# A two-layer sequence kernel: prefix in steps of 512 tokens, other order of the first loads

**Trace summary.** How to read it: one execution, slowest core, us unless ns; L and a number is a source line. 1 busy time by engine, 2 the same in 40 slices (tenths; PEclk the granted TensorE clock), 3 DMA queues, 4 the chain that set the end, 5 groups by cost and what they waited for, 6 DMA issues and landing times.

```text
span 452.1 us, 7250 instructions; the slowest of 8 cores (450.6 to 452.1 us)
## 1 busy us (share of the span) xinstructions
PE 431.5 (95%) x2284; PEld 207.9 (46%) x2284; DVE 292.7 (65%) x483; ACT 167.9 (37%) x182; POOL 211.2 (47%) x242
## 2 busy tenths in 40 slices
PE   6399999999999999997999999999999999999996
PEld 2365444544444444433445444444444444444443
DVE  0847655375556888985876756666666666764776
ACT  1686644454543733431415324032142141222240
POOL 0881101166566435683366553454553454656210
PEclk9599999999999999998999999999999999999999
DMA  7999921546564735340110211202124112111114
GB/s 203 226 213 192 223 94 49 146 150 146 208 163 164 237 97 184 129 122 25 49 57 37 94 49 47 93 14 83 46 93 141 46 49 93 41 55 54 41 48 186
DMA packets 15957, 49.58 MB, mean 110 GB/s; under 512 B 2202, under 2 KB 2202, under 8 KB 15920
## 3 DMA queue, kind: packets, MB, share of 16 engines
q1 hardware_dynamic: 9072, 31.51, 20.1%
q0 software_dynamic: 6272, 15.52, 15.6%
q10 hardware_dynamic: 576, 2.10, 1.7%
HBM read 47.32 MB, written 8.39 MB: 123 GB/s over the span
## 4 chain that ended last, share of the span: by engine, by line
PE 90%; DVE 3%; issue 2%; DMA 2%; ACT 2%; POOL 0%; DVEq 0%; SPq 0%; ACTq 0%; POOLq 0%
PE PS L359 56%; PE PS L488 13%; PE PS L508 12%; PE PS L327 3%; DMA XT<-x_pre 2%; PE PS L351 2%; PE PS L343 2%; PE PS L452 1%; ACT lnc L782 1%; PE PS L469 1%; ACT lnT L790 1%; DVE bn L585 0%; DVE bn L586 0%; DVE KP L735 0%; DVE X L684 0%
## 5 line engine op out<-in xcount | busy, mean ns | idle before, releaser
L359 PE MATMUL PS<-lnT,WV 128*128 128x512 bf16 x496 | 115.0, 379 | 0.3 <-DVE KP L735 0.3
L359 PE MATMUL PS<-lnT,WK 128*128 128x512 bf16 x496 | 115.1, 379 | 0.0
L816 ACT ACTIVATE TH<-PS 128x512 f32<-128x512 f32 x32 | 19.1, 598 | 167.1 <-PE PS L359 167.1
L359 PEld LDWEIGHTS PS<-lnT,WK 128*128 128x128 bf16 x496 | 47.7, 98 | 59.8 <-issue 3.8
L359 PEld LDWEIGHTS PS<-lnT,WV 128*128 128x128 bf16 x496 | 47.9, 98 | 55.7 <-issue 0.7
L359 PE MATMUL PS<-lnT,WR 128*128 128x512 bf16 x256 | 60.5, 379 | 0.0
L488 PE MATMUL PS<-WO,yT 128*128 128x512 bf16 x256 | 59.4, 386 | 0.1
L508 PE MATMUL PS<-WF,ln2T 128*128 128x512 bf16 x256 | 57.7, 379 | 0.0
L911 POOL TENSOR_TENSOR rs<-ve,kconst 128x1 f32<-128x1 f32 x32 | 19.7, 617 | 74.4 <-DVE ve L590 74.3
L782 ACT ACTIVATE lnc<-XT,nb,rs 128x1024 bf16<-128x1024 f32 x27 | 33.5, 1239 | 38.8 <-POOL nb L914 38.8
L934 POOL TENSOR_TENSOR SQ<-SQ,iota 128x512 f32<-128x512 f32 x28 | 45.8, 1637 | 4.0
(11 more groups left out here) (101 smaller groups left out, 483.0 us busy)
## 6 DMA issues: line engine op xcount, KB each, us to landing
XT<-x_own SPq DMA_DIRECT2D x18, 512.0 KB, 4.9
XR<-x_own SPq DMA_DIRECT2D x14, 512.0 KB, 3.3
out<-X SPq DMA_DIRECT2D x14, 512.0 KB, 2.7
XT<-x_pre SPq DMA_DIRECT2D x10, 512.0 KB, 8.9
X<-WfT POOLq DMA_DIRECT2D x8, 512.0 KB, 4.5
WK<-WkT POOLq DMA_DIRECT2D x8, 256.0 KB, 13.4
WV<-WvT POOLq DMA_DIRECT2D x8, 256.0 KB, 15.0
WR<-WrT POOLq DMA_DIRECT2D x8, 256.0 KB, 5.2
```

Source lines behind the costliest of these rows:

```text
L359: ins = e.matmul(psum, W[:, m * 1024 + kc * 128: m * 1024 + (kc + 1) * 128], lnT[:, o:o + 512], start=(kc == 0), stop=(kc == 7))
```

**Timings so far.**

| | before |
|---|---|
| time, median of 3 runs | 454.1 us (453.86 to 454.28) |
| the profiled execution's own time | 453.68 us |
| its span in the profile, slowest core | 452.1 us |
| PE busy | 431.5 us (95%) |
| DVE / ACT / POOL busy | 292.7 / 167.9 / 211.2 us |
| granted TensorE clock, mean | 0.985 |
| K products (128 x 512 output), mean | 379 ns x496 |
| V products, mean | 379 ns x496 |

**Task.**

```python
x = x + attn(layernorm(x)); out = x + ffn(layernorm(x))      # x [4, 4096, 1024] f32

attn(x):  r = sigmoid(x @ Wr.T); k = x @ Wk.T; v = x @ Wv.T   # weights 1024 x 1024
          scale = exp(t * log(sigmoid(decay)))                 # t = 0..4095, per feature
          state = cumsum(k * v / clip(scale, 1e-10), axis=t) * scale
          return rmsnorm(r * state, ln_w) @ Wo.T
ffn(h):   return h @ W.T + b + h @ (up_aux @ (lora_up @ (lora_down @ down_aux))).T
```

**Patch.**

- The prefix has 32 steps; step n computes K and V of tile n mod 8 for one quarter of 512 tokens. K banks are 0 and 1, V banks 2 and 3, transposes use 4 to 7; the decay factor, the product and the sum work on 512 columns.
- x chunks 0 and 1 are loaded as two halves of 64 tokens, one half from SyncE, one from ScalarE, in front of all else; then 2 (SyncE) and 3 (ScalarE). Chunks 4 to 7 are each asked for when K tile 1, 2, 3, 4 has landed.
- GpSimd asks for K tile 0 at its start and for all other K and V tiles between and right behind its work on chunks 0 to 3. Chunks 4 to 7 are taken up in the steps 1, 2, 4 and 5, chunks 8 to 23 in the steps from 8 on.
- VectorE copies the transposes of chunks 2 and 3, ScalarE all others.
- 28 products of zeros stand ahead of the first transpose, 5 more behind each of the first two. The first eight half projections take tiles 0 and 1 of quarter 0.

The core of the diff:

```diff
-NP, NO, NG = 16, 32, 16
+NP, NO, NG = 32, 32, 16
...
-                return d_x[c], 16
-            return d_x[(c - 8) % 3], 16 * ((c - 8) // 3 + 2)
+                return d_x[c], 32 if c < 2 else 16
+            k = (c - 8) % 3
+            return d_x[k], 16 * ((c - 8) // 3 + (3 if k < 2 else 2))
...
-            k = (1, 5, 3, 7)[c % 4] if c < 8 else 6 + c % 2 if c < 23 else 1
+            k = 4 + c % 4 if c < 8 else 4 + c % 2 if c < 23 else 1
...
+        norm_step = {4: 1, 5: 2, 6: 4, 7: 5}
+        for c in range(8, 24):
+            norm_step[c] = 8 + (c - 8) // 2 * 3 + c % 2
+        def norm_of(n):
+            return next((c for c in norm_step if norm_step[c] == n), None)
+        def turn_of(n):
+            return next((c for c in norm_step if norm_step[c] + 2 == n and c < 23), None)
+        def wait_turned(e, c):
+            if c in (2, 3):
+                e.wait_ge(v_ev, c - 1)
+            else:
+                e.wait_ge(a_ev, c + 1 if c < 2 else c - 1)
...
-                e.wait_ge(a_ap, c - 3 if c < 11 else c - 2)
+                e.wait_ge(a_ap, 8 if c < 11 else c - 2)
...
+            for c in range(2):
+                e.dma_start(out=x_tile(c)[0:64], in_=x_pre[c * 128:c * 128 + 64, :]
+                            ).then_inc(x_sem(c)[0], 16)
+            e.dma_start(out=ident[:], in_=id_h).then_inc(d_id, 16)
             e.dma_start(out=cst[:], in_=cst_h).then_inc(d_cst, 16)
-            x_load(0)
-            e.dma_start(out=ident[:], in_=id_h).then_inc(d_id, 16)
             x_load(2)
-            e.wait_ge(d_x[0], 16)
-            x_load(4)
-            e.wait_ge(d_x[2], 16)
-            x_load(6)
+            for c in range(4, 8):
+                e.wait_ge(d_wk[c - 3], 16)
+                x_load(c)
...
                                    lnT[:, o:o + 512], start=(kc == 0), stop=(kc == 7))
                 return ins
-            def k_bank(n):
-                return 2 * (n % 2)
-            def v_bank(n):
-                return 6 if n == 1 else 4
+            def zeros(count):
+                for _ in range(count):
+                    e.matmul(bank(7), warm[:, 0:128], warm[:], start=True, stop=True)
             e.wait_ge(v_kc, 3)
-            for _ in range(24):
-                e.matmul(bank(0), warm[:, 0:128], warm[:], start=True, stop=True)
+            zeros(28)
             turn(0)
+            zeros(5)
             turn(1)
+            zeros(5)
             turn(2)
-            e.wait_ge(a_ev, 2)
+            wait_turned(e, 1)
             e.wait_ge(d_wk[0], 16)
             proj_half(bank(0), WK, 0, 0, 0)
             e.wait_ge(d_wv[0], 16)
-            proj_half(bank(4), WV, 0, 0, 0)
+            proj_half(bank(2), WV, 0, 0, 0)
             turn(3)
-            turn(4)
-            e.wait_ge(a_ev, 4)
-            proj_half(bank(0), WK, 0, 0, 1)
-            proj_half(bank(4), WV, 0, 0, 1)
-            turn(5)
             e.wait_ge(d_wk[1], 16)
-            proj(bank(2), WK, 1, 0)
-            turn(6)
+            proj_half(bank(1), WK, 1, 0, 0)
             e.wait_ge(d_wv[1], 16)
-            proj(bank(6), WV, 1, 0)
-            turn(7)
-            e.wait_ge(a_ev, 6)
-            proj_half(bank(1), WK, 0, 1, 0)
-            proj_half(bank(5), WV, 0, 1, 0)
-            e.wait_ge(a_ev, 8)
-            proj_half(bank(1), WK, 0, 1, 1).then_inc(p_k, 1)
-            proj_half(bank(5), WV, 0, 1, 1).then_inc(p_v, 1)
-            proj(bank(3), WK, 1, 1).then_inc(p_k, 1)
-            proj(bank(7), WV, 1, 1).then_inc(p_v, 1)
+            proj_half(bank(3), WV, 1, 0, 0)
+            wait_turned(e, 3)
+            proj_half(bank(0), WK, 0, 0, 1).then_inc(p_k, 1)
+            proj_half(bank(2), WV, 0, 0, 1).then_inc(p_v, 1)
+            proj_half(bank(1), WK, 1, 0, 1).then_inc(p_k, 1)
+            proj_half(bank(3), WV, 1, 0, 1).then_inc(p_v, 1)
             for n in range(2, NP):
-                blk, m = n // 8, n % 8
+                q, m = n // 8, n % 8
                 if n < 8:
                     e.wait_ge(d_wk[m], 16)
-                if n == 8:
-                    block_ready(2)
+                elif m == 0:
+                    block_ready(q)
                 e.wait_ge(v_uk, n - 1)
-                proj(bank(k_bank(n)), WK, m, 2 * blk)
-                if n == 8:
-                    for c in turns_of(n):
-                        turn(c)
-                    e.wait_ge(v_uv, n)
-                    proj(bank(v_bank(n)), WV, m, 2 * blk)
-                    block_ready(3)
-                proj(bank(k_bank(n) + 1), WK, m, 2 * blk + 1).then_inc(p_k, 1)
+                proj(bank(n % 2), WK, m, q).then_inc(p_k, 1)
+                if turn_of(n) is not None:
+                    turn(turn_of(n))
                 if n < 8:
                     e.wait_ge(d_wv[m], 16)
-                if n != 8:
-                    for c in turns_of(n):
-                        turn(c)
-                    e.wait_ge(v_uv, 1 if n == 2 else n)
-                    proj(bank(v_bank(n)), WV, m, 2 * blk)
-                proj(bank(v_bank(n) + 1), WV, m, 2 * blk + 1).then_inc(p_v, 1)
+                e.wait_ge(v_uv, n - 1)
+                proj(bank(2 + n % 2), WV, m, q).then_inc(p_v, 1)
             def low_rank(k):
                 pair = 2 if k % 2 == 0 else 4
                 if k == 0:
-                    e.wait_ge(v_uk, 16)
+                    e.wait_ge(v_uv, NP)
                     e.wait_ge(d_lora, 64)
                 elif k == 1:
-                    e.wait_ge(v_uv, 16)
+                    wait_turned(e, 22)
                     e.wait_ge(v_m, 1)
                 elif k == 2:
                     e.wait_ge(v_m, 2)
...
-            for c in range(5, 8):
-                stats(c)
+            for c in (2, 3):
+                e.wait_ge(p_t, c + 1)
+                e.tensor_copy(lnT_chunk(c),
+                              turn_bank(c).rearrange("p (k t) -> p k t", k=8)
+                              ).then_inc(v_ev, 1)
...
+                if n >= 2:
+                    e.wait_ge(v_uv, n - 1)
+                e.scalar_tensor_tensor(kp_own(n), e_own(n), cE[:, m:m + 1],
+                                       bank(n % 2), ALU.min, ALU.mult
                                        ).then_inc(v_uk, 1)
-                stats(8 + n)
+                if n >= 8 and norm_of(n) is not None:
+                    stats(norm_of(n))
...
-                e.scalar_tensor_tensor(KP[:], KP[:], 1.0, bank(6 if n == 1 else 4, 2),
+                e.scalar_tensor_tensor(kp_own(n), kp_own(n), 1.0, bank(2 + n % 2),
                                        ALU.mult, ALU.mult,
                                        accum_out=acc[:, n:n + 1]).then_inc(v_uv, 1)
-            e.wait_ge(v_uv, 16)
+                if n < 8 and norm_of(n) is not None:
+                    stats(norm_of(n))
...
-            x_load(1)
-            x_load(3)
+            for c in range(2):
+                e.dma_start(out=x_tile(c)[64:128],
+                            in_=x_pre[c * 128 + 64:c * 128 + 128, :]
+                            ).then_inc(x_sem(c)[0], 16)
+            e.dma_start(out=x_tile(3)[:], in_=x_pre[3 * 128:4 * 128, :]
+                        ).then_inc(x_sem(3)[0], 16)
             e.wait_ge(v_kc, 1)
             e.activation(out=kc_[:, 1:2], in_=kc_[:, 0:1], func=AF.Exp
                          )
-            e.wait_ge(d_x[1], 16)
-            x_load(5)
             normalise(0)
-            for c in range(1, 8):
-                normalise(c)
-                if c == 1:
-                    x_load(7)
-                evacuate(c - 1)
-                if c == 2:
-                    e.wait_ge(d_cst, 16)
-                    e.activation(out=e8[:], in_=cst[:, 0:8], func=AF.Exp, scale=-1.0
-                                 ).then_inc(a_pro, 1)
-                if c == 5:
-                    e.wait_ge(v_pro, 3)
-                    e.activation(out=lnd[:], in_=dec[:], func=AF.Ln
-                                 ).then_inc(a_pro, 1)
-                    e.wait_ge(a_pro, 2)
-                    e.activation(out=cE[:], in_=lnd[:], func=AF.Exp, scale=2047.0,
-                                 bias=kc_[:, 0:1]).then_inc(a_pro, 1)
-            evacuate(7)
+            normalise(1)
+            evacuate(0)
...
             for n in range(NP):
-                for c in turns_of(n):
-                    evacuate(c)
+                if turn_of(n) is not None:
+                    evacuate(turn_of(n))
                 if n + 2 < NP:
                     decay_prefix(n + 2)
-                normalise(8 + n)
-            e.wait_ge(v_pro, 14)
+                if norm_of(n) is not None:
+                    normalise(norm_of(n))
...
-            e.wait_ge(d_x[0], 16)
             weights(WK, Wk_h, 0, d_wk)
+            e.iota(iota[:], pattern=[[1, 512]], base=0, channel_multiplier=0,
+                   allow_small_or_imprecise_dtypes=True).then_inc(g_init, 1)
+            e.wait_ge(d_x[0], 32)
             weights(WV, Wv_h, 0, d_wv)
```

(148 more changed lines are left out.)

**Effect.** New time over old: 1.0119, so slower.

The changed kernel takes 459.56 us (median of 5 runs, 458.66 to 461.15), the kernel before 454.28 us in the same comparison (453.86 to 454.83). The ratio is 1.0119, with a 95% interval of 1.0104 to 1.0135: slower by 5.3 us. The forecast was 448.8 us. Some executions of these kernels ran with the cores of one die at a lower granted clock and took 50 us and more longer; all times and ratios here are of the others.

A forecast was written before the change was run, and what follows sets the result against it. The prediction took TensorE to set the end, with only the beginning to gain: near 3 us, about 1.5 us and about 1.5 us, about 6 us, less some 0.7 us, giving 448.8 us, range 446 to 452 us.

The forecast's parts named there:

- the number of matmuls stays, so a gain can come from this beginning alone: Whole kernel: K and V matmul count is unchanged, so only the start, before TensorE is steadily busy, can gain; about 6 us.
- First term: Start of the prefix: x chunks 0 and 1 loaded in front land chunk 0 at about 8 us, near 3 us earlier.
- Second term: First transposes and half projections: four more zero products keep TensorE's clock from falling, giving back about 1.5 us.
- Third term: Before the second half projections: products with tile 1 fill the wait and VectorE copies; about 1.5 us gained.
- A tile that lands late, 0.7 us: Deduction from the gain at the start: a tile landing late costs some 0.7 us.
- The rival in the forecast: Steps 2 to 7: late chunk 4 to 7 or tile makes TensorE wait, eating 6 us, ending at 457 us; slower 0.10.

**Why the prediction was wrong.**

The forecast said: TensorE sets the end, only its first 25 us can be gained, and the change takes about 6 us there, less some 0.7 us lost for a late tile: 448.8 us. Measured were 459.56 us against 454.28 us. So the forecast is off by 10.8 us: about half is a gain at the start that never came, the other half a loss that it had no term for.

**The main cause of the slowdown was not in the sum at all: GpSimd's in-order program in the last third of the prefix.** The step that failed is "the number of matmuls stays, so a gain can come from this beginning alone", with a loss looked for in the steps 2 to 7 only: it took "the matmuls stay the same in number" for "their waits stay the same". But the change makes the chunks of x come at one per 5.6 us, in pairs 3.9 us apart, instead of one per 7.35 us, while GpSimd keeps between two of them its wait for an output weight tile and 2.85 us of scaling it. The next chunk's rsqrt stands behind that, up to 4.3 us after its statistics are ready (before: 0.2 us), then ScalarE's normalisation, then TensorE's transpose. TensorE fell behind by 4.6 us between 100 and 180 us on the mean core, against 1.4 us before, and by 8.7 us on the slowest core of the profiled execution, where GpSimd stood 10.0 us in four such waits. With the scaling and its wait left out, the mean core fell behind by 1.3 us, and the kernel took 455.49 us, 1.0016 of the kernel before (0.9994 to 1.0037): 4 of the 5.3 us are gone. With all of the computation kept and two tiles scaled at once behind every second chunk it took 456.63 us. GpSimd, 47% busy on the page before, did not appear in the forecast; what counted was the order of its work between two chunks.

The Trainium skill, page "GPSIMD Engine Reference", section "Engine selection", advises VectorE for elementwise work and calls GpSimd with one input "roughly line-rate". In this trace such an operation, 128 x 1024 float32 to bf16 with a factor for each partition, takes 2.85 us on GpSimd, where VectorE takes 1.28 us for one with two inputs on 128 x 1024 float32; the trace does not bear out "roughly line-rate". No run did this scaling on VectorE.

**First term, chunk 0 lands 3 us earlier: right, even too small, and of no use.** VectorE's first statistics began at 5.7 us instead of 10.8 us on the slowest core of each kernel, and 3.9 us earlier on the mean of the eight. But the first projection needs chunks 0, 1 and the place behind the transpose of chunk 2 in TensorE's order. Chunk 2 lands at 16.2 to 17.3 us, because up to four K and V tiles asked for in the meantime share the DMA with it. The first projection began at 22.6 us on the slowest core, 1.4 us later than before, and 2.1 us later on the mean core. The forecast took the time of the first chunk for the time of the stage. With the first tiles asked for only behind chunk 2, that chunk landed at 11.8 to 12.4 us and the first projection began at 18.3 to 18.9 us: the sharing is shown. That kernel took 456.96 us.

The Trainium skill, page "DMA: Bandwidth & Descriptors", section "Queues, rings and completion order", says that each of the 16 DMA engines goes round robin between the queues that have work, packet by packet. By that rule an early request of GpSimd takes its share from a request that SyncE made before it, and the trace agrees: on the slowest core chunk 2, asked for at 3.4 us, took 13.6 us to land beside the tiles, and V tile 0, asked for 2.7 us after it, landed 0.3 us before it.

**Second term, the clock does not fall: wrong.** TensorE was idle for 4.9 us in front of the third transpose, while it waited for chunk 2, and the granted clock was 0.66 from 20 to 25 us, where it was 0.63 before. Worked out from the granted clock and the busy time up to 60 us, half speed cost TensorE's real work 2.5 us on the mean core, before 3.1 us: of the 1.5 us of that term 0.6 us were gained.

**Third term, products of tile 1 and VectorE's copies fill the wait: right in mechanism.** Once begun, the eight half products ran without a hole on the slowest core, and VectorE's copy took 0.68 us where ScalarE's takes 1.00 us. That gain went into making up for the later start: at 35 us the two kernels were within 1 us of each other.

**"A tile that lands late, 0.7 us": nothing in this kernel, and too little for a kernel that wins the first term.** In the changed kernel no core waited for a K or V tile in the prefix. But the 2.8 us that the kernel with chunk 2 first had in hand at 25 us were down to 1.0 us at 60 us, because chunk 4 then came 0.9 to 2.5 us late. With chunks 4 to 7 alone asked for sooner, each when the chunk two before it has landed, the kernel took 458.37 us, not told apart from the changed kernel. With all three at once (chunk 2 first, chunks 4 to 7 sooner, no scaling) the K and V tiles came late, 4.5 to 6.6 us of waiting, and it took 458.39 us. Whichever of them went first, the others were missing. In steps of 512 tokens a pair of K and V tiles feeds TensorE for 3.45 us, in steps of 1024 tokens for 6.9 us, so the first steps ask for twice the weight bytes per microsecond, 152 GB/s for 0.52 MB in 3.45 us, beside x, of a DMA that moved 156 to 224 GB/s from 20 to 35 us in the two kernels in which TensorE waited for tiles (mean of eight cores, the DMA busy throughout). That this rate is what binds is argued from these numbers; no run changed it.

**The rival in the forecast**, late chunks or tiles in steps 2 to 7 ending at 457 us, named a loss in the wrong place: from 25 to 60 us the changed kernel fell about 1 us further behind the kernel before, and part of that was still half speed up to 27.7 us.

**The slowest core.** 2.5 of the 5.3 us are spread between the cores, which the forecast had no term for. With GpSimd's wait gone the distance of the slowest core to the median one was 2.6 us instead of 3.6 us, before 1.1 us. A part is a second price of the same holes. In the changed kernel, in the one with chunk 2 first and in the one with chunks 4 to 7 sooner, the slowest core of the profiled execution, and no other, had a hole of 2.31, 2.54 or 2.06 us between 105 and 150 us with the granted clock at half speed behind it, about 1.7 us more each; holes of up to 1.9 us on the other cores were followed by no fall. What makes up the rest of the spread stays open, and with it the last 1.2 us by which the kernel without scaling is above the kernel before.

**What to carry to other kernels.**

Before a stage is cut into smaller steps, write down for each engine that serves it what stands in its program between two of its services, and compare that with the new distance, not with its busy share. For a start that hangs on loads, name the last load that the first real product needs, in the order of the programs, and count all bytes that are under way ahead of or beside it; the landing of the first one says nothing. A smaller step asks for its weights faster.

**What the runs showed of the hardware.**

- A transfer gets slower with what is asked for beside it, on other queues too: the same chunk of 512 KB, asked for at 3.4 us, took 13.6 us to land with up to four weight tiles of the GpSimd queue beside it and was there at 11.8 to 12.4 us without them.
- The output weight tiles, 512 KB each, took a median of 5.4 us to land in the kernel before and of 9.3 us where x, WR and they were asked for closer together (same core, same buffer; over the eight cores 4.3 to 6.8 us and 6.0 to 9.3 us).
- After 4.9 us of idle TensorE the granted clock was down to half speed (1.2 of 2.4 GHz) for part of the next 5 us: 0.66 on average. In the kernel with chunk 2 first, core 7, where the longest idle up to then was 2.0 us, it stayed at 1.00.
- Later in the prefix single holes of 2.31, 2.54 and 2.06 us in otherwise unbroken work were each followed by half speed, where eight products took 3.55 us in place of 1.89 us; holes of up to 1.9 us were not.
